# Order of the node steps within a tick of layer 0 of a graph network, on three engines

**Trace summary.** The page is one execution under the profiler, slowest core; times in us unless marked ns, Lnnn a source line. Parts: engine busy times, 40 slices in busy tenths (PEclk is TensorE's granted clock), DMA queues, the critical chain, the costliest instruction groups (busy, mean ns, idle before and its releaser), DMA issues.

```text
span 2746.2 us, 42498 instructions
## 1 busy us (share of the span) xinstructions
PE 1724.2 (63%) x11565; PEld 1488.3 (54%) x11663; DVE 1663.4 (61%) x5512; ACT 1368.7 (50%) x3959; POOL 1503.2 (55%) x1572
## 2 busy tenths in 40 slices
PE   5467777777777777776633334766665655666670
PEld 4355665566566666655533234666665554656660
DVE  3666657666666666776535434877664544455568
ACT  3466656566666566875424433666542322223224
POOL 2466665666666666655566665655554555454510
PEclk9788888888888888988755555777786777777795
DMA  6365655654333333323533334666554544555541
GB/s 184 92 147 121 151 133 128 141 129 117 84 82 84 85 86 82 87 73 104 133 88 97 91 100 137 182 170 181 162 169 135 152 139 128 147 153 169 151 139 48
DMA packets 336879, 342.00 MB, mean 125 GB/s; under 512 B 67138, under 2 KB 266684, under 8 KB 336634
## 3 DMA queue, kind: packets, MB, share of 16 engines
q1 hardware_dynamic: 279998, 231.80, 32.5%
q0 software_dynamic: 50176, 104.07, 12.9%
q10 hardware_dynamic: 6460, 3.34, 0.5%
HBM read 246.09 MB, written 90.16 MB: 122 GB/s over the span
## 4 chain that ended last, share of the span: by engine, by line
PE 27%; DVE 26%; issue 18%; another core or an unknown queue 15%; DVEq 5%; ACT 4%; SPq 1%; DMA 0%; ACTq 0%
PE bank L1634 8%; PE bank L998 5%; DVEq L739 4%; PE bank L1613 3%; PE bank L1286 3%; PE bank L1259 3%; DVE ring L1159 2%; PE bank L1299 2%; DVE ring L1169 2%; DVE ring L1174 2%; DVE bank L1183 2%; DVE rt L975 1%; PE bank L1295 1%; DVE ring L1164 1%
## 5 line engine op out<-in xcount | busy, mean ns | idle before, releaser
L921 POOL DMA_INDIRECT gtab<-ring,idx x784 | 755.0, 963 | 591.6 <-ACT ring L940 283.8
L1048 POOL DMA_INDIRECT ra<-ptab,gis x784 | 748.0, 954 | 526.9 <-issue 197.7
L998 PE MATMUL bank<-ring 128*128 128x78 f32 x1568 | 311.0, 350 | 311.1 <-issue 238.3
L937 ACT ACTIVATE rt<-rt 128x256 f32<-128x256 f32 x536 | 217.5, 408 | 509.7 <-DVE rt L977 382.1
L998 PEld LDWEIGHTS bank<-ring 128*128 128x128 f32 x1568 | 284.7, 263 | 330.0 <-issue 265.2
L1259 PEld LDWEIGHTS bank<-ring 128*128 128x128 f32 x1568 | 229.3, 213 | 188.9 <-issue 146.9
L1064 ACT ACTIVATE ring<-bank 128x512 f32<-128x512 f32 x196 | 116.7, 596 | 420.3 <-remote 369.2
L1259 PE MATMUL bank<-ring 128*128 128x78 f32 x1568 | 237.0, 292 | 117.2 <-issue 84.8
L1634 PE MATMUL bank<-ring 128*128 128x130 f32 x1312 | 232.4, 328 | 93.4 <-issue 77.1
L1286 PE MATMUL bank<-wm,ring 128*128 128x128 f32 x1568 | 259.7, 317 | 31.6 <-issue 24.2
L1286 PEld LDWEIGHTS bank<-wm,ring 128*128 128x128 f32 x1568 | 253.7, 231 | 32.1 <-issue 19.3
(11 more groups left out here) (284 smaller groups left out, 3671.8 us busy)
## 6 DMA issues: line engine op xcount, KB each, us to landing
ring<-in_edge_attr SPq DMA_DIRECT2D x196, 256.0 KB
ring<-gtab SPq DMA_DIRECT2D x89, 393.0 KB
gtab<-ring SPq DMA_DIRECT2D x36, 687.8 KB
ra<-in_edge_weight SPq DMA_DIRECT2D x132, 128.0 KB
ring<-gtab SPq DMA_DIRECT2D x49, 327.5 KB
ring<-reld SPq DMA_DIRECT2D x196, 78.0 KB
ring<-gtab SPq DMA_DIRECT2D x49, 262.0 KB
ra<-ptab,gis POOLq DMA_INDIRECT x784
```

What stands on the lines that cost most here:

```text
L921: G.indirect_dma_start(out=gtab[group_of(i)][:, :], out_offset=bass.IndirectOffsetOnAxis(ap=idx[:, n, i:i + 1], axis=0), in_=row[i % NE][: ...
L937: k = S.activation(prl[i % NPR][:, n, :], prl[i % NPR][:, n, :], ACT.Identity, accum_out=lgs[i % 2][:, n:n + 1])
L998: k = T.matmul(bk[:, 256:256 + W], row[i % NE][:, n, 0:H], od2[i % NO2][:, n, :], start=(first and n == 0), stop=(n == 3), skip_group_chec ...
L1048: G.indirect_dma_start(out=gp[i % NGP][:, n, :], out_offset=None, in_=ptab[:, :], in_offset=bass.IndirectOffsetOnAxis(ap=gis[:, n, i:i + 1 ...
```

**Old kernel.**

- time, median of 3 runs: 2725.52 us (2715.52 to 2743.56)
- the profiled execution: its time, its span: 2747.98 us, 2746.2 us
- TensorE matmul, busy: 1724.2 us (63%)
- VectorE, busy: 1663.4 us (61%)
- GpSimd, busy: 1503.2 us (55%)
- ScalarE, busy: 1368.7 us (50%)
- TensorE between 300 and 1200 us, busy in each 300 us: 219.0, 228.5, 228.3 us
- granted clock of TensorE there: 0.84, 0.86, 0.87

**Computes.**

```python
radial = exp(coeff * (edge_weight[:, None] - offsets) ** 2)         # 50 offsets
h = silu(concat([x[src], x[dst], radial]) @ Wm1 + bm1)              # per edge
h = silu(h @ Wm2 + bm2)
messages = h @ Wm3 + bm3
out = segment_sum(messages, dst, num_segments=N)                    # per node from here
u = silu(concat([x, out]) @ Wu1 + bu1)
u = u @ Wu2 + bu2
u = silu(u @ Wi1 + bi1)
x = layernorm(x + u @ Wi2 + bi2)
```

**Modification.** Within a tick of layer 0 the operations are the same, with the same waits, in another order. TensorE does the node products first, in the order `n3`, `n2`, `n1`, `n0`. VectorE does its node steps ahead of the one-hot by `dst`. ScalarE does `nr` first in its tick, and `nu` ahead of the silu of the first message product, behind square and exp of the radial part.

```diff
         def layer_act(e):
             for t in TICKS:
+                j, bl, n = pair_at(t, 3)
+                if j is not None:
+                    e.wait_ge(s["n2"], j + 1)
+                    e.wait_ge(s["n3"], j)
+                    S.activation(nr[:, 0:n, :], banks[4][:, 0:n * P].rearrange("p (u f) -> p u f", u=n), ACT.Silu,
+                                 bias=b21[:, :]).then_inc(s["nr"], 1)
                 i = chunk(t, 5)
                 ...
                     radial_exp(v, v).then_inc(s["rad"], 1)
+                j, bl, n = pair_at(t, 1)
+                if j is not None:
+                    e.wait_ge(s["nz"], j + 1)
+                    e.wait_ge(s["n1"], j)
+                    S.activation(nu[:, 0:n, :], nz[:, 0:n, :], ACT.Silu).then_inc(s["nu"], 1)
                 i = chunk(t, 3)
                 ...
-                j, bl, n = pair_at(t, 3)
                 ...
-                j, bl, n = pair_at(t, 1)
                 ...
                 batch_act(e, t)
         def layer_dve(e):
                 ...
-                i = chunk(t, 2)
-                if i is not None:
-                    e.wait_ge(s["rad"], i + 1)
-                    e.wait_ge(s[f"rb{i % 3}"], 16 * (i // 3 + 1))
-                    V.tensor_scalar(rad[i % NRD][0:W, :], ...).then_inc(s["otd"], 1)
                 j, bl, n = pair_at(t, 4)
                 ...
                     k.then_inc(s["nz"], 1)
+                i = chunk(t, 2)
+                if i is not None:
+                    e.wait_ge(s["rad"], i + 1)
+                    e.wait_ge(s[f"rb{i % 3}"], 16 * (i // 3 + 1))
+                    V.tensor_scalar(rad[i % NRD][0:W, :], ...).then_inc(s["otd"], 1)
                 batch_dve(e, c, t)
         def layer_pe(e):
             for t in TICKS:
+                j, bl, n = pair_at(t, 4)
                 ...
+                    k.then_inc(s["n3"], 1)
+                j, bl, n = pair_at(t, 3)
                 ...
+                j, bl, n = pair_at(t, 2)
                 ...
+                    k.then_inc(s["n1"], 1)
+                j, bl, n = pair_at(t, 0)
                 ...
+                    k.then_inc(s["n0"], 1)
                 first = True
                 i = chunk(t, 7)
                 ...
                     T.matmul(bk[:, :], qw[i % NQW], rad[i % NRD], start=False, stop=True, ...).then_inc(s["h1p"], 1)
-                j, bl, n = pair_at(t, 4)
                 ...
-                    k.then_inc(s["n0"], 1)
                 batch_pe(e, t)
```

More of the change, by code:

```diff
@@ L1213, in layer_dve @@
                         V.tensor_copy(okr[:, :], okv[0:1, 0:1]).then_inc(s["ok"], 1)
-                i = chunk(t, 2)
-                if i is not None:
-                    e.wait_ge(s["rad"], i + 1)
-                    e.wait_ge(s[f"rb{i % 3}"], 16 * (i // 3 + 1))
-                    V.tensor_scalar(rad[i % NRD][0:W, :], rb[i % 3][0:W].rearrange("p s e -> p (s e)"), pcol[0:W], None,
-                                    ALU.is_equal).then_inc(s["otd"], 1)
                 j, bl, n = pair_at(t, 4)
@@ L1245, in layer_dve @@
                     k.then_inc(s["nz"], 1)
+                i = chunk(t, 2)
+                if i is not None:
+                    e.wait_ge(s["rad"], i + 1)
+                    e.wait_ge(s[f"rb{i % 3}"], 16 * (i // 3 + 1))
+                    V.tensor_scalar(rad[i % NRD][0:W, :], rb[i % 3][0:W].rearrange("p s e -> p (s e)"), pcol[0:W], None,
+                                    ALU.is_equal).then_inc(s["otd"], 1)
                 batch_dve(e, c, t)
@@ L1251, in layer_pe @@
             for t in TICKS:
+                j, bl, n = pair_at(t, 4)
+                if j is not None:
+                    bk = banks[4]
+                    tables_read(e, t)
+                    e.wait_ge(s["nr"], j + 1)
+                    for u in range(n):
+                        T.matmul(bk[:, u * P:(u + 1) * P], onesb[:, :], bias3[:, 2, :], start=(u == 0), stop=False,
+                                 skip_group_check=True)
+                        k = T.matmul(bk[:, u * P:(u + 1) * P], nr[:, u, :], wi2[:, :], start=False, stop=True,
+                                     skip_group_check=True)
+                    k.then_inc(s["n3"], 1)
+                j, bl, n = pair_at(t, 3)
+                if j is not None:
+                    tables_read(e, t)
+                    e.wait_ge(s["nt"], j + 1)
+                    T.matmul(banks[4][:, 0:n * P], w21[:, :], nt_[:, 0:n, :], start=True, stop=True,
+                             skip_group_check=True).then_inc(s["n2"], 1)
+                j, bl, n = pair_at(t, 2)
+                if j is not None:
+                    tables_read(e, t)
+                    e.wait_ge(s["nu"], j + 1)
+                    for u in range(n):
+                        k = T.transpose(banks[4][:, u * P:(u + 1) * P], nu[:, u, :], ident)
+                    k.then_inc(s["n1"], 1)
+                j, bl, n = pair_at(t, 0)
+                if j is not None:
+                    e.wait_ge(s["acch"], NDONE[j])
+                    e.wait_ge(s["nx"], j)
+                    tables_read(e, t)
+                    for u, b in enumerate(bl):
+                        T.matmul(banks[4][:, u * P:(u + 1) * P], xT[:, b * P:(b + 1) * P], wu1[:, 0, :], start=(u == 0), stop=False,
+                                 skip_group_check=True)
+                        T.matmul(banks[4][:, u * P:(u + 1) * P], onesb[:, :], bias3[:, 1, :], start=False, stop=False,
+                                 skip_group_check=True)
+                        k = T.matmul(banks[4][:, u * P:(u + 1) * P], acch[:, b * P:(b + 1) * P], w31[:, :], start=False, stop=True,
+                                     skip_group_check=True)
+                    k.then_inc(s["n0"], 1)
                 first = True
```

**Effect.** Run time went up by 1.3%.

Slower by 1.3%: 2772.56 us, median of ten runs (2761.57 to 2786.76), beside 2742.80 us for the kernel before in ten runs. The ratio is 1.0129, with a 95% interval of 1.0094 to 1.0164.

What follows compares the result with a forecast made beforehand. The prediction took the VectorE-TensorE handshake to hold layer 0's ticks. For 25 pairs, 109 us counted of 170 gross, less 30 us price, gave 79 us net, taken as 70: 2655 us, range 2590 to 2730.

Steps and rivals of the forecast that it cites:

- What bounds layer 0: Layer 0, 300 to 1200 us: no engine is full; gathers' buffer waits, 201.8 us, are the most it could give back.
- the handshake of VectorE and TensorE: Layer 0's ticks: each of the two engines waits for the other's previous tick, and this holds the ticks.
- The gross gain: VectorE's three node steps: of 115.6 us idle in 17 pairs, 74 us counted as won, 109 us for 25 pairs.
- The prediction's doubt: VectorE's node-step waits: 83.0 of 115.6 us were released by something "remote"; only half of that was counted.
- The price: TensorE's tick start: a node product waits for ScalarE's silu of the tick before; 30 us for 25 pairs, half hit.
- The strongest way to lose: TensorE's counts and message products queue behind late node operands: 120 us against 74 to 109 us regained, time 2755 us.

**Why the prediction was wrong.**

The kernel became slower, 1.0129 times (1.0094 to 1.0164), where a gain of 70 us was forecast; its 2772.56 us lie above the range, which ended at 2730. The kernel before, with 2742.80 us in the same series, lay above it too, so it is the direction that shows the prediction wrong. The main cause: in TensorE's in-order loop the change put products whose operands another engine still had to make ahead of message work that was ready. With TensorE's order alone put back, and VectorE and ScalarE left changed, the kernel took 2727.38 us against 2729.98 us, ratio 1.0009 (0.9973 to 1.0046). With TensorE's order alone changed it took 1.0474 times the time of before. So the new orders of VectorE and ScalarE together cost nothing that can be measured, and in the full change they take back most of what TensorE's order loses: before the last node product TensorE stood idle for 86.1 us in 900 us with its own order alone changed, and for 18.3 us in the full change, where ScalarE makes that product's operand first in its tick. Undoing TensorE's part gives no gain over the kernel before either.

**What bounds layer 0: wrong.** The prediction held that the handshake of VectorE and TensorE holds the ticks, and that up to 201.8 us of the gathers' waits in 900 us could be given back. In the stretch before any node step (190 to 330 us) a tick already took 6.02 us: 93 gathers in 140 us, of which GpSimd was busy or issuing for 112.2 us. Between 300 and 1200 us, with node steps, it took 6.19 us (582 gathers in 900 us). If the pace without node steps stays, the most that their order could win there is what 145.5 ticks took beyond 6.02 us each, about 24 us by this estimate. Later ticks bear it out: timed by ScalarE's silu of the messages between 330 and 1200 us, two ticks without a node step of VectorE took 6.1 to 6.2 us a tick, and two with one 6.2 to 6.3. With half of the gathers left out a tick took 4.83 us in the first stretch, and the kernel 0.9215 times its time; the granted clock of TensorE also rose there, from 0.83 to 0.98, so how much of it the gathers do by themselves is open. The way to see the bound beforehand was to ask for the gathers' waits where no node step runs.

**The gross gain: wrong, the step that failed first.** The prediction took VectorE's waits at its three node steps, 115.6 us in 17 pairs, and counted 74 of them as won. They did fall, by 98.1 us, to 17.5 us. But VectorE then waited 81.0 us more at the first step of its ticks (158.3 to 239.3 us), which needs TensorE's counts and sums. With TensorE's order alone put back both went back, to 110.6 and 152.0 us. A wait that leaves a line is a gain only if the next wait on the same engine doesn't take it over. The prediction's doubt, that half of the part put down to "remote" might not hang on the order, doesn't describe this: at the three steps these waits fell from 83.0 to 5.3 us, and at the first step of the tick they rose from 30.4 to 67.9 us.

**The price: right mechanism, wrong size.** TensorE's wait for ScalarE's silu was put at 30 us for 25 pairs. Before the product that needs it, TensorE's idle time rose from 1.2 to 3.8 us a pair (21.9 us in 18 pairs, 64.5 us in 17), which is about 64 us more for 25. The prediction counted a table load and exp of 2.4 us for half of the pairs and nothing for the others. In the 8 pairs in which ScalarE had loaded a table for the silu, behind exp, TensorE waited 5.2 us on average, as ScalarE had the silu of the messages and a second table load ahead of it too; in the 9 others it waited 2.6 us. Part of VectorE's new wait above is this same wait seen from the other engine, so the two don't add. What TensorE loses also delays the buffers that the gathers need: their waits for the product that frees a buffer rose from 68.1 to 97.7 us, while those put down to "remote" fell from 133.7 to 114.9 us.

**The strongest way to lose** that the prediction gave, message products that queue behind node operands which come late, is what happened; it gave it 2755 us, and 0.16 to any loss of over 1%. But it set 120 us of price against a gain of 74 to 109 us, and both were too large: TensorE's wait grew by about 64 us for 25 pairs, at one product, and of the gain hardly anything came. That its sum, 29.5 us above the 2725.52 us it started from, comes near the 29.8 us between the measured medians is luck.

**Left open:** with ScalarE's silu moved back behind the first silu of the messages, TensorE's idle time before its product rose from 64.5 to 88.9 us and the ratio stayed at 1.0136 (1.0065 to 1.0207), so the idle time at one product alone doesn't give the time. How much of the loss goes by TensorE's clock (granted 0.86 before and 0.85 after between 300 and 1200 us) is not shown.

**What to carry to other kernels.**

In an in-order engine, put first the work whose operands have been ready longest, and last what another engine is still making. Before counting a wait as won, look at the next wait on the same engine, and at a stretch of the same loop without the work in question: if its pace is nearly the same there, the pace is set elsewhere. When a step is moved ahead, move its producer first and its consumer only as far as the producer's time allows: here the consumer moved alone cost 4.7%, and with the producers moved too 1.3%. None of the orders that were run was faster than the kernel before, which fits a pace that is set elsewhere.

**What the runs showed of the hardware.**

A step that waits for a TensorE product can start long after the end that the profile gives for its matmuls. Before the change the last matmuls of one node product end at 709.20 us by the profile, and the VectorE step that waits for this product alone starts at 714.77, 5.6 us later, though VectorE stood idle for the last 4.54 us of it. The Trainium skill's page "Perfetto Trace Analysis" (section "Tensor Engine Instruction (MATMUL, LD_WEIGHTS)") says that this end is an estimate and that the semaphore follows once PSUM has acknowledged the writes. The 5.6 us fit that; that the acknowledgement made them is not shown.

The profile puts such waits down to "remote", and they go with the gathers: in the 140 us ahead of any node step, the waits put down to "remote" fell from 48.6 us to none on ScalarE's silu of the messages, and from 26.7 us to none on GpSimd, when half of the gathers were left out. Halving them took away descriptor issue, packets and bytes at once, and TensorE's granted clock rose from 0.83 to 0.98, so which of these brings the late starts was not settled.
